# A two-layer interaction network on one core: pair sums in eight parts of the TensorE array, mixed weights turned by transposes

### What is the reference?

```python
# x: (512, 39, 64) f32; W0: (39, 39, 128), W1: (39, 128, 128)
x0 = h = x
outs = []
for W in (W0, W1):
    h = jnp.einsum('bid,bjd,ijh->bhd', x0, h, W)
    outs.append(h)
return jnp.concatenate(outs, axis=1).sum(axis=-1)     # (512, 256)
```

### What was edited?

Eight parts, and transposes.

The sums: each sample of a pair is contracted on its own 64 partitions into a bank of its own, and the products are cut into strips of 32 rows, so that a pair of samples has eight products where it had two; the moving operand loses its zeros. A bank takes twice as many pairs, of one sample each. The rows of a tile lie without a gap (110, 100, 110 and 109 partitions of the sums, where they were 114, 114, 114 and 123). The setup: the row of W0 is multiplied with up to four fields of W1 in one product into one bank, the mixed parts are transposed into a second, ScalarE copies the first out, and VectorE adds the second to it. The output goes in two DMAs for each batch.

```diff
-        GROUP = [6, 12, 6, 12]
+        GROUP = [12, 24, 12, 24]
+        STRIP = 32
...
 # VectorE
-            mixed_weights(0)
+            mixed_of_quarters(0)
+            mixed_within_quarters(0)
             dve.wait_ge(emptied, FIELDS)
             dve.wait_ge(z_ready, 1)
-            mixed_weights(1)
+            mixed_of_quarters(1)
+            for k in range(5):
+                add_turned(k)
+            mixed_within_quarters(1)
             dve.wait_ge(z_ready, 2)
-            for u in range(UNITS):
+            for k in range(5, 20):
+                add_turned(k)
+            products(0)
+            for k in range(20, len(PORTIONS)):
+                add_turned(k)
+            for u in range(1, UNITS):
...
+            def add_turned(k):
+                half, kind, i, n = PORTIONS[k]
+                c = c_place(half, kind, i, n)
+                rows = X_ROWS if kind == "x" else W_ROWS
+                bank = banks[(FIELDS + 2 * k + 1) % RING]
+                dve.wait_ge(filled, FIELDS + 2 * k + 2)
+                dve.wait_ge(c_copied, k + 1)
+                nc.vector.tensor_tensor(c, c, bank[0:rows, 0:n * HID].rearrange("p (s h) -> p s h", h=HID), ALU.add)\
+                    .then_inc(c_added, 1)
...
 # ScalarE, one copy for each bank of a pass
-                    nc.scalar.copy(view(... + 2 * t, (B, count), (1, 2 * some), rows=(0, rows)), ...)
+                    for of in range(2):
+                        act.wait_ge(filled, g + 2 - of)
+                        nc.scalar.copy(view(... + of * PAIRS + t, (B, count), (1, some), rows=(0, rows)), ...)
...
 # TensorE, setup
-                    for m in range(n):
-                        nc.tensor.matmul(to, view(w0_row0 + half * PAIR_SPAN + first, (1, rows)),
-                                         view(w1_0 + (first_field(half, kind) + i) * HID, (1, HID)), start=True, stop=False)
-                        done = nc.tensor.matmul(to, view(z, (1, rows)), view(ident0, (1, HID)), start=False, stop=True)
+                nc.tensor.matmul(claim(g)[0:rows, 0:n * HID], view(w0_row0 + half * PAIR_ROWS + first, (1, rows)),
+                                 view(w1_0 + (first_field(half, kind) + i) * HID, (1, n * HID)),
+                                 start=True, stop=True).then_inc(filled, 1)
+                bank = claim(g + 1)
+                for m in range(i, i + n):
+                    done = nc.tensor.transpose(bank[0:rows, (m - i) * HID:(m - i + 1) * HID], view(z, (1, rows)),
+                                               view(ident0, (1, HID)))
...
 # TensorE, sums of pair t in pass p
-                for part, (r0, r1) in enumerate([(0, FIRST_PART[tile]), (FIRST_PART[tile], rows)]):
-                    done = nc.tensor.matmul(
-                        bank[PART * part:PART * part + r1 - r0, 0:count * 2 * some]
-                        .rearrange("p (i b) -> p b i", b=2 * some)[:, 2 * (t - t0):2 * (t - t0) + 2, :],
-                        view(prod0[(2 * p + hf) % PRODS] + in_unit * W_ROWS + r0, (1, r1 - r0)),
-                        view(single0 + t * SLOTS + first, (PAIRS * SLOTS, 2), (1, count)), start=True, stop=True)
+                        for r0 in range(0, rows, STRIP):
+                            r1 = min(r0 + STRIP, rows)
+                            for of, bank in enumerate(pair_of_banks):
+                                on = (of * P // 2, (of + 1) * P // 2)
+                                done = nc.tensor.matmul(
+                                    bank[r0:r1, 0:count * some].rearrange("p (i b) -> p b i", b=some)[:, t - t0, :],
+                                    view(prod0[(2 * p + hf) % PRODS] + in_unit * W_ROWS + r0, (1, r1 - r0), rows=on),
+                                    view(single0 + (of * PAIRS + t) * SLOTS + first, (1, count), rows=on),
+                                    start=True, stop=True)
```

More of the change, by code:

```diff
@@ L31 @@
 RECT0 = 60
[L33 to L38, removed]
 def w_pairs(half):
@@ L54, in x_pairs @@
     return [(base + a, base + QUARTER + c) for a in range(QUARTER) for c in range(QUARTER)]
-def place(row, first):
-    return row if row < first else PART + row - first
 def cin_kernel(nc: bass.Bass, x_dense: bass.AP, x_single: bass.AP, w0_square: bass.AP, w0_rows: bass.AP,
@@ L110, in cin_kernel @@
         w1_0 = take(FIELDS * HID)
-        w0_row0 = take(2 * (W_SPAN + X_SPAN))
-        PAIR_SPAN = W_SPAN + X_SPAN
+        w0_row0 = take(2 * (W_ROWS + X_ROWS))
+        PAIR_ROWS = W_ROWS + X_ROWS
         OTHERS = [FIELDS - HALF, HALF]
@@ L118, in cin_kernel @@
         w0_row_raw0 = w0_raw0 + SLOTS * SLOTS
-        assert w0_row_raw0 + 4 * PAIR_SPAN <= dense0[2]
+        assert w0_row_raw0 + 4 * PAIR_ROWS <= dense0[2]
         w0_sym0 = c_xa0
@@ L123, in cin_kernel @@
         z_other0 = [s_w0, c_w0[1]]
[L124 to L127, removed]
+        z_own0 = [s_w0 + OTHERS[0] * PAIR_ROWS, dense0[2]]
+        one_second0 = z_own0[0] + HALF * W_ROWS
+        assert one_second0 + TILES * HID <= prod0[0] and z_own0[1] + HALF * W_ROWS <= ident0
+        assert z_other0[1] + OTHERS[1] * PAIR_ROWS <= c_xb0
         c1_second0 = prod0[2]
@@ L145, in cin_kernel @@
         z_ready = sem("z_ready")
+        c_copied = sem("c_copied")
+        c_added = sem("c_added")
         filled = sem("filled")
@@ L182, in slot_of, with emptied_through, c_place @@
             return field if field < HALF else field + 1
-        SETUP_BANKS = FIELDS + sum(len(weight_banks(h)) for h in range(2))
+        PORTIONS = [(half, *portion) for half in range(2) for portion in weight_banks(half)]
+        SETUP_BANKS = FIELDS + 2 * len(PORTIONS)
+        def emptied_through(g):
+            return g - 2 * len(PORTIONS)
+        def c_place(half, kind, i, n):
+            if kind != "x":
+                return view(c_w0[half] + slot_of(first_field(half, kind) + i) * HID, (HID, n), (1, HID), rows=(0, W_ROWS))
+            if half == 0:
+                return view(c_xa0 + (1 + i) * HID, (HID, n), (1, HID), rows=(0, X_ROWS))
+            return view(c_xb0 + 2 * HID * i + HID, (2 * HID, n), (1, HID), rows=(0, X_ROWS))
         def banks_through(p):
-            counts = [len(groups(t)) for t in range(TILES)]
+            counts = [2 * len(groups(t)) for t in range(TILES)]
             return SETUP_BANKS + (p + 1) // TILES * sum(counts) + sum(counts[:(p + 1) % TILES])
@@ L195, in banks_through_unit @@
                 return banks_through(p)
-            return banks_through(p - 1) + (HALF_PAIRS - 1) // GROUP[p % TILES] + 1
+            return banks_through(p - 1) + 2 * ((HALF_PAIRS - 1) // GROUP[p % TILES] + 1)
         block = ctx.enter_context(nc.Block())
@@ L206, in _ @@
                                     pattern=[[-1, HID]], channel_multiplier=1).then_inc(ident_ready, 1)
[L207 to L211, removed]
             for h in range(2):
-                nc.gpsimd.memset(view(z_own0[h], (1, HALF * W_SPAN)), 0.0).then_inc(z_zeroed, 1)
-            zero_between(0)
+                nc.gpsimd.memset(view(z_own0[h], (1, HALF * W_ROWS)), 0.0).then_inc(z_zeroed, 1)
             nc.gpsimd.memset(view(y0[1] + (HALF - 1) * Y_WIDTH[1], (1, Y_WIDTH[1])), 0.0).then_inc(z_zeroed, 1)
             nc.gpsimd.memset(view(single0, (1, 2 * PAIRS * SLOTS)), 0.0).then_inc(single_zeroed, 1)
-            pool.wait_ge(z_ready, 1)
-            zero_between(1)
         @block.sync
@@ L271, in _ @@
                                     view(w0_raw0, (1, SLOTS), (SLOTS, SLOTS)), ALU.add).then_inc(w0_ready, 1)
-            nc.vector.tensor_tensor(view(w0_row0, (1, 2 * PAIR_SPAN)), view(w0_row_raw0, (1, 2 * PAIR_SPAN)),
-                                    view(w0_row_raw0 + 2 * PAIR_SPAN, (1, 2 * PAIR_SPAN)), ALU.add).then_inc(w0_ready, 1)
+            nc.vector.tensor_tensor(view(w0_row0, (1, 2 * PAIR_ROWS)), view(w0_row_raw0, (1, 2 * PAIR_ROWS)),
+                                    view(w0_row_raw0 + 2 * PAIR_ROWS, (1, 2 * PAIR_ROWS)), ALU.add).then_inc(w0_ready, 1)
             dve.wait_ge(one_loaded, 32)
@@ L276, in _, with mixed_of_quarters, mixed_within_quarters @@
             nc.vector.tensor_tensor(one_c, one_c, view(one_second0, (1, TILES * HID)), ALU.add).then_inc(one_ready, 1)
-            def mixed_weights(half):
+            def mixed_of_quarters(half):
+                n, width, y, zf = OTHERS[half], Y_WIDTH[half], y0[half], z_other0[half]
+                nc.vector.tensor_tensor(view(zf + W_ROWS, (QUARTER, QUARTER), (1, QUARTER), (PAIR_ROWS, n)),
+                    view(y + QUARTER * n, (width, QUARTER), (n, QUARTER), (1, n)),
+                    view(y + QUARTER * width, (n, QUARTER), (width, QUARTER), (1, n)), ALU.add)
+            def mixed_within_quarters(half):
                 n, width, y, zf, zn = OTHERS[half], Y_WIDTH[half], y0[half], z_other0[half], z_own0[half]
@@ L282, in mixed_weights @@
                 add = nc.vector.tensor_tensor
[L285 to L289, removed]
                 for q in range(2):
```

(164 more changed lines are left out.)

8 lines of the change are left out of this document (3 added, 5 removed).

### What does the profiler show before the change?

One profiled execution on the slowest core, in us unless ns is written; L12 is line 12 of the kernel. 1 busy time (PEld: TensorE's weight loads), 2 busy tenths in 40 slices (PEclk: granted clock), 3 DMA queues, 4 the chain that ended last, 5 costly groups with the idle time before them and its releaser, 6 DMA issues.

```text
span 355.3 us, 11893 instructions
## 1 busy us (share of the span) xinstructions
PE 341.1 (96%) x5688; PEld 321.8 (91%) x5688; DVE 152.8 (43%) x182; ACT 114.7 (32%) x210; POOL 10.2 (3%) x14
## 2 busy tenths in 40 slices
PE   0899999999998999999999999999999999999997
PEld 0566699999997999999999999999999999999996
DVE  3104559910039535808172680808177171903000
ACT  1266643333364052233205222421422141232300
POOL 9100000000000000000000000000000000000000
PEclk9999999999999999999999999999999999999999
DMA  8940334000022000820000063000006000000000
GB/s 307 383 96 2 136 161 148 2 1 2 2 57 96 2 4 4 199 100 4 17 2 4 2 160 141 2 18 2 4 3 145 9 2 17 4 2 4 4 0 15
DMA packets 4352, 20.06 MB, mean 56 GB/s; under 512 B 592, under 2 KB 1104, under 8 KB 3920
## 3 DMA queue, kind: packets, MB, share of 16 engines
q1 hardware_dynamic: 3728, 18.79, 16.3%
q10 hardware_dynamic: 576, 0.52, 0.4%
HBM read 18.78 MB, written 0.52 MB: 54 GB/s over the span
## 4 chain that ended last, share of the span: by engine, by line
PE 96%; DMA 1%; DVE 1%; issue 1%; SPq 0%; ACT 0%
PE out_ps L508 36%; PE stage L474 35%; PE stage L435 8%; PE stage L455 7%; PE stage L457 7%; PE stage L438 2%; DMA arena<-in_w_rows 1%; DVE arena L270 1%; DVE arena L272 0%; SPq L238 0%; ACT arena L399 0%
## 5 line engine op out<-in xcount | busy, mean ns | idle before, releaser
L508 PE MATMUL out_ps<-arena 114*128 114x128 f32 (+2 forms) x968 | 128.7, 294 | 0.0
L474 PE MATMUL stage<-arena 128*60 128x80 f32 (+4 forms) x4096 | 126.0, 227 | 1.6 <-issue 1.6
L474 PEld LDWEIGHTS stage<-arena 128*50 128x50 f32 (+2 forms) x4096 | 123.6, 128 | 3.7 <-issue 1.9
L508 PEld LDWEIGHTS out_ps<-arena 114*128 114x128 f32 (+1 forms) x968 | 121.7, 192 | 5.2
L408 ACT COPY arena<-stage 114x480 f32<-114x480 f32 (+4 forms) x136 | 72.5, 540 | 136.6 <-PE stage L474 136.6
L334 DVE TENSOR_TENSOR arena<-arena 128x3200 f32<-128x3200 f32 x16 | 55.8, 3487 | 59.6 <-PE stage L474 59.5
L435 PE MATMUL stage<-arena 128*128 128x380 f32 (+1 forms) x78 | 35.5, 539 | 10.0 <-DVE arena L272 10.0
L455 PE MATMUL stage<-arena 128*114 128x128 f32 x234 | 44.7, 273 | 0.0
L457 PE MATMUL stage<-arena 128*114 128x128 f32 x234 | 44.7, 273 | 0.0
L457 PEld LDWEIGHTS stage<-arena 128*114 128x114 f32 x234 | 33.6, 178 | 0.0
L455 PEld LDWEIGHTS stage<-arena 128*114 128x114 f32 x234 | 33.6, 178 | 0.0
(11 more groups left out here) (21 smaller groups left out, 35.1 us busy)
## 6 DMA issues: line engine op xcount, KB each, us to landing
arena<-in_x_dense SPq DMA_DIRECT2D x8, 640.0 KB, 6.4
arena<-in_x_single SPq DMA_DIRECT2D x16, 320.0 KB, 4.9
arena<-in_c_first SPq DMA_DIRECT2D x1, 2560.0 KB, 8.8
arena<-in_w SPq DMA_DIRECT2D x2, 640.0 KB, 6.8
arena<-in_c_second SPq DMA_DIRECT2D x1, 1280.0 KB, 5.2
arena<-in_w SPq DMA_DIRECT2D x1, 1216.0 KB, 9.5
arena<-in_w_square SPq DMA_DIRECT2D x1, 800.0 KB, 4.1
arena<-in_c_one SPq DMA_DIRECT2D x2, 256.0 KB, 9.8
```

The source lines that it names most:

```text
L474: done = nc.tensor.matmul(bank[PART * part:PART * part + r1 - r0, 0:count * 2 * some] .rearrange("p (i b) -> p b i", b=2 * some)[:, 2 * (t ...
L508: done = nc.tensor.matmul(to, sums, w, start=tile == 0 and s == 0, stop=last, skip_group_check=True)
```

### How fast was the old version?

| what | value |
|---|---|
| time, median of 3 runs | 355.78 us |
| the profiled execution's own time | 357.09 us |
| its span in the trace | 355.3 us |
| TensorE matmul busy | 341.1 us (96%), 5,688 instructions |
| TensorE weight load busy | 321.8 us (91%), 5,688 instructions |
| VectorE busy | 152.8 us (43%) |
| ScalarE busy | 114.7 us (32%) |
| granted TensorE clock | 1.00 |
| bytes moved by DMA | 20.06 MB, 56 GB/s |

### What happened to the run time?

Slower: a run takes 94.3% more time than it did.

The time rose from 355.89 us (median of 4 runs, 355.58 to 356.35) to 699.1 us (median of 4, 686.51 to 704.08). The ratio is 1.943, with a 95% interval of 1.918 to 1.968; it is taken from the two shorter of those four executions (686.51 and 696.74 us), and the profile is of the longest (704.08 us, span 702.3), 2.6% above the shortest.

The account below looks back on a forecast made before the run. The prediction took TensorE to bound the kernel, with 96% of the chain of waits. From 356 us it took 37 us off for the sums and 4 us net for the setup, giving 315 us, range 290 to 362.

Parts of the forecast that it names:

- the price of the 32 instructions: Sums: a pair issues 32 instructions, loads included, instead of 8; at an assumed 3 ns each, 96 ns.
- eight products overlap as two did: Sums: eight products in eight parts overlap, so a pair costs 68 ns, about 65 in narrow tiles.
- 28 to 58 less: Sums: 58 us less if the products overlap, 28 us less if instruction issue sets the pace; 37 was taken.
- the weighing is left alone: Weighing: one of TensorE's two equal parts, 128.7 us, which the change does not touch.
- The setup, put at 4 us net: Setup: transposes replacing products save 13 us, most returning as waits for VectorE's additions; 4 us net saved.
- The strongest way to the other side: Sums: one part's instructions start in order, only two overlap; 280 ns a pair, about 150 us more, about 500 us total.
- the 0.31 given to a slower kernel: Whole kernel: chance given to a slower result, against 0.66 for faster by over 0.2% and 0.03 for within 0.2%.

### Why was the prediction wrong?

The forecast was 315 us (290 to 362), faster than before; measured were 699.1 us, against 355.9.

**The main cause of the 343 us lost is the supply of instructions to TensorE.** A pair of samples now needs 32 instructions for its sums, weight loads included, where it needed 8. They arrive in blocks of 256; TensorE has one block ahead, and the next came 3.45 us or more after the one before in all but a few cases, which is 13.5 ns an instruction. The sums took 439 us in 128 blocks, 3.43 us a block with those that came while TensorE was weighing. With strips of 64 rows in place of 32 (16 instructions a pair) the sums took 207 us and the kernel 449.7; with strips of 32 over the whole depth of 128 partitions, again 16 a pair, 201 us and 431.9, blocks 3.45 us apart although each held more work; with 8 a pair, the new setup kept, the kernel took 355.5 us. That is the count of instructions at work, not the shape of the parts.

**The step that failed is the price of the 32 instructions.** The prediction assumed 3 ns each, 96 ns a pair, without a row that showed it. Measured were 439.1 us / 1,024 = 429 ns a pair, 13.4 ns an instruction. It saw that a pair would issue 32 instructions where it issued 8, and priced the issue of each, not their arrival. Inside a run of 128 matmuls, where the instructions are at hand, they took about 4.1 ns each, not far from the 3; the supply made it 13.4. The trace of before could have warned: its page has 0.72 MB in 44 packets on the instruction queue, so a packet is 16.4 KB, or 256 instructions for the 11,376 matmuls and loads of TensorE; and the 138 ns that eight instructions take in a wide tile make 4.4 us a packet. Four times the instructions in half the time would have asked for a packet every 0.55 us, and no row of before shows the supply to be that fast. It shows the opposite: the only "issue" time of the sums before, 1.6 us, has the same mark. It lies in the first pass with 40 columns, where the products are the quickest (start, duration, shape, count, idle time before):

```profile
111.10 3.18 PE L474 MATMUL stage<-arena 128*50 128x40 f32 x128 [1.09 <-issue]
114.83 0.67 PE L474 MATMUL stage<-arena 128*50 128x40 f32 x21 [0.55 <-issue]
```

A run of 128 lasts 3.18 us there, and the next begins 3.73 us after it began.

**That eight products overlap as two did:** only in part, even where instructions were at hand. The first run of 128 at full clock has a record of 1.30 us, of which the last product takes about 0.25; 1.05 us over 127 are 8.3 ns a product and 132 ns for the 16 matmuls of a pair, where the forecast wanted 68 and before had 138. In a narrow tile, also at full clock, the pace is the same with half the columns:

```profile
347.31 2.35 PE L493 MATMUL stage<-arena 64*32 64x21 f32 x258
```

That is 8.2 ns a product and 131 ns a pair, where the forecast wanted 65 and before had 97 to 111 (6.20 and 7.13 us for the 64 pairs of a pass). What limits it inside a block was not tested. So even with instructions always at hand, at this rate, the wide tiles would have gained about 6 ns a pair and the narrow ones lost 20 or more: by this estimate 132 x 1,024 = 135 us for the sums, 9 us more than before and not 28 to 58 less.

**That the weighing is left alone:** its instructions are, its time is not. It took 173.5 us with its idle time, against 128.7, because the gaps in the sums bring the granted clock from 1.00 to 0.50, and it is still low when the weighing begins: in the first one it read 0.50 up to 150 us and 1.00 from 152 us on, and its 80 instructions took 11.08 us where before they took 9.20. Together that is 45 us that the forecast did not have; with the sums in two parts again the clock stayed at 1.00 and the weighing took 128.7 us. The Trainium skill, "TensorE: Matmul & The Clock Gate", section "What's actually happening", has two levels, 1.2 and 2.4 GHz, and the low one for an engine that has been idle; the trace agrees, with 0.50 and 1.00.

**The setup, put at 4 us net:** the start came 10 us earlier, and a transpose is one instruction of about 0.11 us (four of them have a record of 0.60 us, the last taking 0.27). What was wrong is small: with the sums back in two parts, the waits for VectorE give 2.7 us back, not 9; the rest of the start went into 8 us of slower sums in the narrow tiles. A pass with 40 columns took 7.66 us where it took 6.20, one with 42 columns 7.66 where it took 7.13, and a wide one 9.07 where it took 9.06. The parts of the narrow tiles were 64/36 and 64/45 rows there, and 50/50 and 59/50 before; that the larger part sets the time is likely, and was not tested by itself.

**The strongest way to the other side**, that only two products overlap however many parts there are, names the wrong mechanism: with strips of 64 rows it would have made 143 ns a pair without gaps; measured were 202, in runs of 128 with gaps. Its 500 us was 200 too low. So the 0.31 given to a slower kernel is no merit of the forecast: the cause behind it did not act.

### What carries over to other kernels?

Before cutting products finer, count the instructions of TensorE, loads included (two of each for an f32 product), and divide the time of the stretch by them: below 13.5 ns an instruction, this kernel starved in any stretch longer than the instructions already at hand. Before the change its passes with 40 columns ran at 97 / 8 = 12 ns, and went without gaps only behind a weighing, where instructions had come meanwhile. Runs of 128 matmuls with "issue" gaps between them, wherever the program's groups end, are the mark of it in a timeline, and the instruction queue's packets are the count. Bigger pieces, as before the change, are the remedy that worked here; the products of the weighing, which are slower, spread among those of the sums made it 627.9 us: that took most of the gaps away (54 of 246 us were left) but left the clock low (0.673 on average).

### What did the runs show of the hardware?

**The blocks.** Runs of 128 matmuls with 128 loads came 3.45 to 3.46 us from start to start where nothing else disturbs, and mostly up to 4.1 us elsewhere; a few were shorter, down to 3.29 us in the changed kernel. The three longest of its intervals, 5.37, 4.84 and 4.57 us (from 105.50, 365.80 and 519.61 us), all lie where data were being loaded, at 150 to 292 GB/s.

**Why 3.45 us.** The windows show when the packet of the next block moves. First the changed kernel, from one run's start to the next's, then the kernel with strips of 32 over the whole depth, whose runs last 2.42 us. The columns are the window and its length, busy time of TensorE's matmuls and loads, VectorE, ScalarE and GpSimd, then the granted clock, the DMA engines' share and GB/s:

```profile
121.53:122.53 1.00, 1.00 (x105) 0.99 (x105) 1.00 (x2) 0.00 (x0) 0.00 (x0) 0.50 0.00 0
122.53:123.53 1.00, 0.46 (x46) 0.34 (x32) 0.18 (x1) 0.00 (x0) 0.00 (x0) 0.50 0.06 16
123.53:124.99 1.46, 0.00 (x1) 0.00 (x0) 0.00 (x0) 0.00 (x0) 0.00 (x0) 0.50 0.00 0
...
134.86:135.86 1.00, 1.00 (x58) 1.00 (x61) 0.00 (x0) 0.45 (x1) 0.00 (x0) 1.00 0.00 0
135.86:136.86 1.00, 1.00 (x71) 1.00 (x63) 0.00 (x0) 0.67 (x2) 0.00 (x0) 1.00 0.06 16
136.86:138.31 1.45, 0.41 (x24) 0.23 (x16) 1.24 (x2) 0.56 (x1) 0.00 (x0) 1.00 0.00 0
```

In both, no data move for 1.00 us behind the start of a run; then it is 16 GB/s over 1.00 us, 16 KB or one packet; then nothing until the next run begins. The trace has the packets from 122.58 to 123.52 us and from 135.95 to 136.95 us: 1.05 and 1.09 us behind the start of a run, 0.94 and 1.00 us long, and 1.47 and 1.36 us ahead of the next run. So a packet does not wait for the end of a run, which comes after 1.45 us in one kernel and 2.42 us in the other; it follows the run's start, and the three times add up to the interval. In the changed kernel it is the same throughout: ahead of the 110 runs behind an "issue" gap a packet ended 1.2 to 1.6 us earlier, and after their starts the next packet began 1.0 us later at the earliest, 1.2 us as a rule, and 3.06 us in the interval of 5.37 us. What takes the time before and behind the packet no run here shows.

**How far ahead.** One block is fetched ahead, and no more here. The block that began at 147.55 us had 4 products of the sums and the 80 of the weighing, so 44 of its 128 matmuls were left behind the weighing; the run there has 171, 44 and 127. One packet moved at 149.02 us, and no other until 160.04 us, about 1 us after those 44 (as an estimate from 8.3 ns each).

The Trainium skill, "Runtime: NRT & Kernel Launch", section "Instruction fetch mechanics", states that instructions come in blocks of 16 KiB, 256 instructions, fetched while the one before executes, and that the cost of crossing a block is mostly hidden. The trace agrees on the size (16.4 KB a packet) and on the fetch while the block before executes; the cost was hidden at 4.6 us of work a block, and not at 3.2 us (0.55 us of idle time, in the kernel before) or at 2.4 us or less, where TensorE stood idle for 1.0 to 2.2 us of every 3.45.
